# Layer-0 node stage of a graph network: the root on ScalarE with a Newton step on VectorE, x added on TensorE, GpSimd idle

### What does this kernel compute?

```python
def _layernorm(x, axis=-1, eps=1e-05):
    m = jnp.mean(x, axis=axis, keepdims=True)
    v = jnp.var(x, axis=axis, keepdims=True)
    return (x - m) / jnp.sqrt(v + eps)

def _L0_gnn_ref(x, edge_index, W1, b1, gamma, beta, W2, b2, eps):
    agg = jax.ops.segment_sum(x[src], dst, num_segments=N)
    h = (1.0 + eps) * x + agg
    h = h @ W1.T + b1
    mean = jnp.mean(h, axis=0)
    var = jnp.mean(jnp.square(h - mean), axis=0)
    h = gamma * (h - mean) * jax.lax.rsqrt(var + BN_EPS) + beta
    h = jax.nn.relu(h)
    return h @ W2.T + b2

x = _layernorm(x + _L0_gnn_ref(x, ...), axis=-1)      # this is x1 in the kernel
```

### What was edited?

The reciprocal root of the variance comes from ScalarE's square root, VectorE's reciprocal and one Newton step, for two groups (128x8 values) at a time. x is added into PSUM by a float32 product with the identity; y stays in PSUM (four banks) and is read there by the statistics and by the scaling. VectorE scales the last tile. GpSimd has nothing to do in this stage. The lags grow: VectorE's and ScalarE's loops reach back nine groups. The class `Norm`, its helpers and GpSimd's loop go; these removals, semaphores and buffers are left out of the diff below.

```diff
-def nodes0(nc, sem, NG, group, geometry, x, agg, x1, eps1, half, root_d, ident, W1T, W2T, bn_scale, bn_shift,
-           onesB, b2_3):
+def nodes0(nc, sem, NG, group, geometry, x, agg, x1, eps1, ident, W1T, W2T, bn_scale, bn_shift, onesB,
+           b2_3):
+    assert NG % 2 == 0
     with ExitStack() as part:
         def sb(name, shape, dt=F32):
             return part.enter_context(nc.sbuf_tensor(name, shape, dt))
 
...
-        turned, lin1, lin2 = ps("n0_turned"), ps("n0_lin1"), ps("n0_lin2")
-        n1 = Norm(part, nc, sem, "n0_norm")
+        turned, lin1, y_p = ps("n0_turned", 2), ps("n0_lin1", 2), ps("n0_y", S)
...
+                dve.memset(stat[:], 1.0).then_inc(cleared, 1)
+                dve.wait_ge(cleared, 1)
+
+                def pair(j, u, lag):
+                    jb, ub, gb = back(j, u, lag)
+                    k = jb * (U // 2) + ub // 2
+                    return ub, gb, k
 
                 def body(j, u):
                     g = j * U + u
-                    jb, ub, gb = back(j, u, 4)
-                    jc, uc, gc = back(j, u, 5)
+                    jb, ub, gb = back(j, u, 9)
+                    if works(gb, NG):
+                        p, t = geometry(gb)
+                        r, s = turn_of(jb, ub)
+                        dve.wait_ge(o_ready, gb + 1)
+                        if late(r):
+                            dve.wait_ge(x1_out[s], r * 16)
+                        dve.tensor_scalar(o[0:p, s, t - 1, :], rows(gb, ub, p, t)[:, t - 1, :],
+                                          rstd[0:p, ub, t - 1:t], shift[0:p, ub, t - 1:t], ALU.mult, ALU.add)\
+                           .then_inc(o_last_ready, 1)
+                    if u % 2 == 0:
+                        ub, gb, k = pair(j, u, 8)
+                        if works(gb, NG):
+                            v = slice(ub, ub + 2)
+                            dve.wait_ge(deviation_ready, k + 1)
+                            dve.reciprocal(guess[:, v], deviation[:, v]).then_inc(guess_ready, 1)
+                            dve.wait_ge(guess_ready, k + 1)
+                            dve.tensor_tensor(square[:, v], guess[:, v], guess[:, v], ALU.mult).then_inc(square_ready, 1)
+                            dve.wait_ge(square_ready, k + 1)
+                            dve.scalar_tensor_tensor(out=error[:, v], in0=square[:, v], scalar=-0.5 / D,
+                                                     in1=spread[:, v], op0=ALU.mult, op1=ALU.mult)\
+                               .then_inc(error_ready, 1)
+                            dve.wait_ge(error_ready, k + 1)
+                            dve.scalar_tensor_tensor(out=rstd[:, v], in0=error[:, v], scalar=1.5, in1=guess[:, v],
+                                                     op0=ALU.add, op1=ALU.mult).then_inc(rstd_ready, 1)
+                            dve.wait_ge(rstd_ready, k + 1)
+                            dve.scalar_tensor_tensor(out=shift[:, v], in0=both[:, v, :, 0], scalar=-0.5,
+                                                     in1=rstd[:, v], op0=ALU.mult, op1=ALU.mult)\
+                               .then_inc(shift_ready, 1)
+                    jb, ub, gb = back(j, u, 6)
+                    if works(gb, NG):
+                        p, t = geometry(gb)
+                        dve.wait_ge(y_ready, gb + 1)
+                        y = rows(gb, ub, p, t)
+                        for c in range(t):
+                            last = dve.bn_stats(stat[0:p, ub, c, :], y[:, c, :])
+                        last.then_inc(stat_ready, 1)
+                    if u % 2 == 1:
+                        ub, gb, k = pair(j, u, 7)
+                        if works(gb, NG):
+                            v = slice(ub, ub + 2)
+                            dve.wait_ge(stat_ready, gb + 2)
+                            dve.tensor_tensor(gap[:, v], stat[:, v, :, 1], stat[:, v, :, 4], ALU.subtract)\
+                               .then_inc(sums_ready, 1)
+                            dve.tensor_tensor(both[:, v], stat[:, v, :, 1:3], stat[:, v, :, 4:6], ALU.add)\
+                               .then_inc(sums_ready, 1)
+                            dve.wait_ge(sums_ready, 2 * k + 2)
+                            dve.scalar_tensor_tensor(out=gap2[:, v], in0=gap[:, v], scalar=D / 4.0, in1=gap[:, v],
+                                                     op0=ALU.mult, op1=ALU.mult).then_inc(gap2_ready, 1)
+                            dve.wait_ge(gap2_ready, k + 1)
+                            dve.scalar_tensor_tensor(out=spread[:, v], in0=both[:, v, :, 1], scalar=D * LN_EPS,
+                                                     in1=gap2[:, v], op0=ALU.add, op1=ALU.add)\
+                               .then_inc(spread_ready, 1)
...
-                        dve.tensor_tensor(y[0:pb, s, 0:tb], lin2[0:pb, ub % 2, 0:tb * D].rearrange(
-                            "p (t d) -> p t d", d=D), xs[0:pb, ub, 0:tb], ALU.add).then_inc(y_ready, 1)
...
             @block.scalar
             def _(act):
                 def body(j, u):
-                    j, u, g = back(j, u, 1)
+                    jb, ub, g = back(j, u, 2)
                     if works(g, NG):
                         p, t = geometry(g)
+                        r, s = turn_of(jb, ub)
                         act.wait_ge(turned_ready, g + 1)
-                        r, s = turn_of(j, u)
                         if late(r):
                             act.wait_ge(lin1_ready, g - S + 1)
-                        act.activation(hT[:, s, 0:t * p], turned[:, u % 2, 0:t * p], ACT.Copy)\
+                        act.activation(hT[:, s, 0:t * p], turned[:, ub % 2, 0:t * p], ACT.Copy)\
                            .then_inc(hT_ready, 1)
-                    jb, ub, gb = back(j, u, 5)
-                    if works(gb, NG):
-                        p, t = geometry(gb)
+                    jb, ub, g = back(j, u, 4)
+                    if works(g, NG):
+                        p, t = geometry(g)
                         r, s = turn_of(jb, ub)
+                        act.wait_ge(lin1_ready, g + 1)
+                        if late(r):
+                            act.wait_ge(y_ready, g - S + 1)
+                        act.activation(rT[:, s, 0:t * p], lin1[:, ub % 2, 0:t * p], ACT.Relu,
+                                       bias=bn_shift[:], scale=bn_scale[:]).then_inc(rT_ready, 1)
+                    jb, ub, g = back(j, u, 8)
+                    if works(g, NG):
+                        p, t = geometry(g)
+                        r, s = turn_of(jb, ub)
+                        act.wait_ge(shift_ready, jb * (U // 2) + ub // 2 + 1)
                         if late(r):
                             act.wait_ge(x1_out[s], r * 16)
-                        norm_apply_act(act, n1, o[:, s], y[:, s], p, t, ub, gb, o_ready)
-                    jb, ub, gb = back(j, u, 1)
-                    if works(gb, NG):
-                        p, t = geometry(gb)
-                        act.wait_ge(lin1_ready, gb + 1)
-                        r, s = turn_of(jb, ub)
-                        if late(r):
-                            act.wait_ge(lin2_ready, gb - S + 1)
-                        act.activation(rT[:, s, 0:t * p], lin1[:, ub % 2, 0:t * p], ACT.Relu,
-                                       bias=bn_shift[:], scale=bn_scale[:]).then_inc(rT_ready, 1)
-                    jb, ub, gb = back(j, u, 6)
-                    if works(gb, NG):
-                        p, t = geometry(gb)
-                        act.wait_ge(o_ready, gb + 1)
-                        act.wait_ge(o_last_ready, gb + 1)
-                        act.dma_start(group(x1, gb), o[0:p, ub % S, 0:t]).then_inc(x1_out[ub % S], 16)
-
-                walk(act, NG, 7, body)
-                for s in range(S):
-                    act.wait_ge(x1_out[s], len(range(s, NG, S)) * 16)
+                        y = rows(g, ub, p, t)
+                        for c in range(t - 1):
+                            last = act.activation(o[0:p, s, c, :], y[:, c, :], ACT.Identity,
+                                                  bias=shift[0:p, ub, c:c + 1], scale=rstd[0:p, ub, c:c + 1])
+                        last.then_inc(o_ready, 1)
+                    if u % 2 == 1:
+                        jb, ub, g = back(j, u, 7)
+                        if works(g, NG):
+                            v = slice(ub, ub + 2)
+                            act.wait_ge(spread_ready, jb * (U // 2) + ub // 2 + 1)
+                            act.activation(deviation[:, v], spread[:, v], ACT.Sqrt, scale=1.0 / D)\
+                               .then_inc(deviation_ready, 1)
+                    jb, ub, g = back(j, u, 9)
+                    if works(g, NG):
+                        p, t = geometry(g)
+                        act.wait_ge(o_ready, g + 1)
+                        act.wait_ge(o_last_ready, g + 1)
+                        act.dma_start(group(x1, g), o[0:p, ub % S, 0:t]).then_inc(x1_out[ub % S], 16)
+
```

(98 more changed lines are left out.)

### Where does the old version spend its time?

How to read it: one execution, slowest core, us unless ns; L and a number is a source line. 1 busy time by engine, 2 the same in 40 slices (tenths; PEclk the granted TensorE clock), 3 DMA queues, 4 the chain that set the end, 5 groups by cost and what they waited for, 6 DMA issues and landing times. The chain is left out here.

```text
span 4826.3 us, 80110 instructions
## 1 busy us (share of the span) xinstructions
PE 4029.2 (83%) x20337; PEld 2838.7 (59%) x20337; DVE 2603.0 (54%) x7776; ACT 2217.7 (46%) x4505; POOL 3687.9 (76%) x4373
## 2 busy tenths in 40 slices
PE   3455366668999799888898988857999999999997
PEld 2444355555666488877888887843444444444443
DVE  2211132227999633333323333337888888888887
ACT  0111000006888633222222222215888888888887
POOL 5777777776999877777777777746777777777777
PEclk7655576669999899999989999978999999999999
DMA  5963398877888644343343443313443434334342
GB/s 198 348 213 100 110 324 282 290 249 244 287 286 287 208 132 125 124 126 117 125 126 115 126 126 116 125 58 126 136 136 133 139 133 137 135 135 139 131 139 84
DMA packets 481208, 804.83 MB, mean 167 GB/s; under 512 B 130264, under 2 KB 143156, under 8 KB 481112
## 3 DMA queue, kind: packets, MB, share of 16 engines
q1 hardware_dynamic: 371358, 607.81, 37.5%
q0 software_dynamic: 63168, 117.46, 8.3%
q10 hardware_dynamic: 46586, 78.43, 4.7%
HBM read 530.15 MB, written 285.15 MB: 169 GB/s over the span
## 5 line engine op out<-in xcount | busy, mean ns | idle before, releaser
L842 POOL TENSOR_TENSOR n_norms_root<-n_norms_spread,half 128x12 f32<-128x12 f32 x205 | 467.6, 2281 | 351.4 <-DVE n_norms_spread L832 351.2
L1647 PE MATMUL n_lin_p<-n_hT,Wf_s 128*128 128x512 f32 x1568 | 704.9, 592 | 1.9 <-ACT n_hT L1669 1.9
L1627 PE MATMUL n_lin_p<-n_act_T,Wf_s 128*128 128x512 f32 x1568 | 703.4, 591 | 3.5 <-DVE n_wT L1703 3.5
L1683 ACT ACTIVATE n_act_T<-n_lin_p,bf_col 128x512 f32<-128x512 f32 (+1 forms) x784 | 537.1, 686 | 289.7 <-PE n_lin_p L1647 287.8
L329 POOL DMA_INDIRECT l_rows<-in_x,idx_cols x392 | 397.2, 1013 | 155.0 <-issue 152.9
L329 POOL DMA_INDIRECT e_xs<-x,e_idx x392 | 403.2, 1029 | 125.2 <-issue 117.6
L324 POOL DMA_INDIRECT agg<-l_sums_back,idx_cols x392 | 404.4, 1032 | 119.5 <-issue 113.7
L706 PE MATMUL l_G<-l_h 128*128 128x129 f32 x1564 | 322.1, 378 | 199.2 <-DVE l_h L638 198.8
L1426 POOL DMA_INDIRECT e_xd<-x,e_idx x392 | 393.8, 1004 | 119.6 <-issue 119.6
L324 POOL DMA_INDIRECT agg<-e_att,e_idx x392 | 390.0, 995 | 124.1 <-issue 119.1
L1647 PEld LDWEIGHTS n_lin_p<-n_hT,Wf_s 128*128 128x128 f32 x1568 | 283.4, 191 | 283.3 <-issue 280.8
(11 more groups left out here) (233 smaller groups left out, 9877.1 us busy)
## 6 DMA issues: line engine op xcount, KB each, us to landing
n_agg<-agg SPq DMA_DIRECT2D x390, 256.0 KB, 3.5
agg<-zeros SPq DMA_DIRECT2D x50, 1000.0 KB
l_x<-in_x SPq DMA_DIRECT2D x195, 256.0 KB, 4.2
l_agg<-agg SPq DMA_DIRECT2D x195, 256.0 KB, 4.0
n_x<-in_x SPq DMA_DIRECT2D x195, 256.0 KB, 3.1
x<-n_o ACTq DMA_DIRECT2D x195, 256.0 KB
e_x_rows<-x SPq DMA_DIRECT2D x195, 256.0 KB
skipped<-e_skip SPq DMA_DIRECT2D x195, 256.0 KB, 3.4
```

The source lines that it names most:

```text
L842: pool.tensor_tensor(n.root[:, u], n.spread[:, u], by_kind(half), ALU.pow).then_inc(n.root_ready, 1)
L1627: mm = pe.matmul(lin2_p[:, 0:t * p], Wf2_s[:, f, :], act_T[:, ub % 2, f, 0:t * p], start=(f == 0), stop=(f == F - 1))
L1647: pe.matmul(lin1_p[:, f, 0:t * p], Wf1_s[:, f * D:(f + 1) * D], hT[:, ub % S, 0:t * p], start=True, stop=True).then_inc(lin1_ready, 1)
L1683: act.activation(act_T[:, ub % 2, f, 0:t * p], lin1_p[:, f, 0:t * p], ACT.Gelu, bias=bf1_col[:, f:f + 1]).then_inc(gelu_ready, 1)
```

### How long did it take before?

| | before |
|---|---|
| time, median of 3 runs | 4835.35 us (4832.68 to 4837.05) |
| profiled execution: time | 4828.07 us |
| profiled execution: span | 4826.3 us |
| mean granted TensorE clock | 0.878 |
| busy, TensorE (PE) | 4029.2 us, 83% |
| busy, VectorE (DVE) | 2603.0 us, 54% |
| busy, ScalarE (ACT) | 2217.7 us, 46% |
| busy, GpSimd (POOL) | 3687.9 us, 76% |

### What was expected?

The prediction took a full TensorE to bound the changed stage: 196 x (3.53 - 2.74) = 155 us, plus some 5 us for the deeper pipeline's end, 4835 + 160 = 4995 us, range 4960 to 5045.

### What happened to the run time?

The kernel now needs 3.4% more time.

| | before | after |
|---|---|---|
| time, median (4 runs each) | 4836.20 us (4832.68 to 4840.67) | 5001.34 us (4996.14 to 5004.44) |
| ratio to before, 95% interval | | 1.0344 (1.033 to 1.0357) |
| profiled execution: time, span | 4828.07 us, 4826.3 us | 4996.14 us, 4993.2 us |
| node stage ends: next stage's first index copy starts | 1663.55 us | 1824.78 us |

A forecast was written before the change was run, and what follows sets the result against it.

The forecast's parts named there:

- two engines were full and the change empties only one: Stage turning layer 0's sums into x1: GpSimd busy 97.02 and TensorE 99.71 of 100 us; only GpSimd is emptied.
- W1 needs only 0.86 us of its 0.99, and 0.13 us of each period was waiting: TensorE's W1 product, priced from the last stage's float32 row: floor 2.61 us of the 2.74 us period.
- the new product costs 0.86 us: x through the identity on TensorE: one more float32 product of 512 columns, 0.86 us added to each period.
- the predicted period, 3.53 us: TensorE's period per group after the change, used in 196 x (3.53 - 2.74) = 155 us.
- a floor that was too low: TensorE's new floor per group, with W1 at 0.86 us: 2.61 + 0.86 = 3.47 us.
- a ceiling that kept W1's 0.99: TensorE's new period if W1's old waiting stays: 3.60 us.
- VectorE's load stays and the longer lags leave room for the root's chain: Newton step roughly replaces VectorE's lost work; VectorE and ScalarE stay below 3.5 us a group, lags fit the root's chain.
- a hidden wait as large as the product could take it in: Rival: TensorE's row hides waits on GpSimd that absorb the product, 2.6 us a group, 4808 us; chance of faster 0.03.
- the pipeline's end costs some 5 us more: End of the deeper pipeline in the changed stage: some 5 us added to the 155 us of longer periods.

### Why was the prediction right, but for two terms?

The main cause of the measured outcome: adding x by the identity is one more float32 product of 512 columns on TensorE, which was full before. It lengthens each of 196 periods from 2.74 to 3.56 us, 161 us against the 165 us by which the kernel became slower. Taken out of the kernel after, it gives the time of before (4830 us against 4834); put into the kernel before by itself, it gives nearly the whole loss (4993 us).

- *That two engines were full and the change empties only one* held. GpSimd was busy for 97 of 100 us in this stage and TensorE for 99.7. With GpSimd's power left out of the kernel before, GpSimd fell to 69 of 100 us and the kernel gained 8 us.
- *That W1 needs only 0.86 us of its 0.99, and 0.13 us of each period was waiting* was wrong; this is the step that failed. The 0.86 us came from four float32 products in a row in the last stage, none of them next to a bfloat16 one. In front of the bfloat16 bias, W1 took 0.96 us in each kernel that kept TensorE full, also where GpSimd was relieved. The waiting was 0.03 us there, and 0.04 to 0.05 us over the whole period: 2.74 against 2.69 us with GpSimd's power left out and 2.70 us with the identity product left out of the kernel after. So the floor before was about 2.70 us, not 2.61.
- *That the new product costs 0.86 us* held as a net cost: 3.56 - 2.70 = 0.86 us against the kernel without it, and 0.82 us against the period before, which had the 0.04 us of waiting in it. From its own start to W2's it takes 0.96 us, but W2's interval shrank from 0.99 to 0.90 us, as the product now has W2's place behind the bias; the prediction didn't foresee this shift. That the predicted period, 3.53 us, came within 0.03 us is partly luck: it lay midway between a floor that was too low and a ceiling that kept W1's 0.99.
- *That VectorE's load stays and the longer lags leave room for the root's chain* held. VectorE's work is 2.58 us a group before and after. TensorE's matmuls show no idle time before them in the stage; with the identity product left out the same chain and lags run at 2.70 us.
- *That a hidden wait as large as the product could take it in* did not happen; the product came on top.
- *That the pipeline's end costs some 5 us more* was not borne out; the prediction took the figure from no row. The stretch behind the stage's last transposes did grow, from 19.2 to 23.6 us, as they now run further ahead of W2. But from its first transposes to the next stage's first index copy the stage as a whole grew by 157.2 us in the traces, no more than the 161 us of its longer periods, so filling and draining the deeper pipeline cost nothing on balance. The other 9.7 us between the two spans lie outside the stage: it begins 4.0 us later, and what follows takes 5.7 us more. That the sum came so near to the measured 165 us with these 5 us in it is luck too.

The Trainium skill, "FP8 and Floating Point Precision", section "TensorE Precision Notes", says that true float32 takes four passes through the array. Its page "TensorE: Matmul & The Clock Gate", section "Back-to-back issue gap", gives N / 2.4 + 2.5 ns as the gap of an isolated matmul at the full clock, and about 131 ns for 512 columns in a stream; estimates from four passes are 4 x 0.216 = 0.86 us and 4 x 0.131 = 0.52 us. The trace agrees with the first even for products in a row in the last stage (0.86 us at a granted clock of 1.00), and not with the second. Beside the bfloat16 bias the trace shows 0.96 us, and there the measurement decides.

### What carries over to other kernels?

When two engines are both full, freeing one is worth only the gap between them: here 0.04 us a period, or 8 us of 4834. Before an elementwise addition goes to TensorE as a product with the identity, look whether TensorE has room in that stage; in float32, 512 columns cost 0.86 us net there, against 0.69 us of VectorE. And price an instruction from rows in which it has the same neighbours: W1, priced from a row of float32 products, took 0.10 us more in front of the bfloat16 bias.

### What did the runs show of the hardware that wasn't expected?

In a row of float32 products, each of the two instructions of a 512-column product starts 0.43 us after the one before it, and float32 transposes behind the row start as promptly. The kernel before in its last stage, the last two instructions of the row and the transposes:

```profile
4005.53 0.59 PE L1647 MATMUL n_lin_p<-n_hT,Wf_s 128*128 128x512 f32 x1
4005.96 0.59 PE L1647 MATMUL n_lin_p<-n_hT,Wf_s 128*128 128x512 f32 x1
4006.39 0.60 PE L1618 MATMUL n_zT_p<-ident,n_z 128*128 128x128 f32 x4
```

Beside the bias, two intervals are some 0.10 us longer. The two instructions of the identity product behind the bias, then of W1 ahead of the next bias, in the kernel after:

```profile
1400.42 0.70 PE L987 MATMUL n_y<-n_x,ident 128*128 128x512 f32 x1
1400.96 0.59 PE L987 MATMUL n_y<-n_x,ident 128*128 128x512 f32 x1
1402.71 0.59 PE L977 MATMUL n_lin<-n_hT,W1T 128*128 128x512 f32 x1
1403.14 0.59 PE L977 MATMUL n_lin<-n_hT,W1T 128*128 128x512 f32 x1
```

The identity's second instruction comes 0.54 us after its first, and W2 follows that one after 0.42 us (1401.38). W1's second comes after 0.43 us, and the bias (1403.67) 0.53 us behind it. So the extra time stands on both sides of the bias, and not where the identity product meets W2; before, W2 stood behind the bias and bore it, with 0.99 us in place of 0.90. The bias differs from its neighbours in its type and in its three rows; which of the two matters, and what in TensorE it is, was not tried.

The square root also brought two loads of ScalarE's function tables, 1.28 us each, which the kernel before doesn't have: one ahead of the stage's first square root (at 1126.8 us of the span) and one ahead of the next stage's first exponential (at 1868.0 us), with none between the groups.

The stages behind the changed one, which the change doesn't touch, also grew by 5.7 us in the traces, from the first index copy to the end of the span: 4826.3 - 1663.55 = 3162.7 us before and 4993.2 - 1824.78 = 3168.4 us after. In the first of them GpSimd issues two gathers and a write by index. The same tile `e_idx` in both traces, first before, then after: count, minimum, median and maximum in ns, first and last start.

```profile
L329 POOL DMA_INDIRECT e_xs<-x,e_idx x392: 1012/1016/1152, 1664.6 to 3176.3; - x196
L1426 POOL DMA_INDIRECT e_xd<-x,e_idx x392: 992/997/1176, 1666.0 to 3177.6; - x196
L324 POOL DMA_INDIRECT agg<-e_att,e_idx x392: 977/989/1127, 1727.6 to 3213.3; - x196
```

```profile
L328 POOL DMA_INDIRECT e_xs<-x,e_idx x392: 1022/1027/1161, 1825.8 to 3344.2; - x196
L1375 POOL DMA_INDIRECT e_xd<-x,e_idx x392: 1003/1007/1169, 1827.2 to 3345.6; - x196
L323 POOL DMA_INDIRECT agg<-e_att,e_idx x392: 974/979/1033, 1889.3 to 3378.7; - x196
```

At the median the gathers take 11 and 10 ns more and the write 10 ns less, 392 x 0.011 = 4.3 us more of GpSimd's time in all; from the first index copy to the last write the stage takes 4.2 us more. With the identity product left out of the kernel after, and with x added by VectorE there, the gathers' medians are 1027 and 1007 ns as well; with the identity product alone in the kernel before they are 1019 and 1000 ns. So the longer gathers go with the rest of the change, not with the product; their cause stays open. With the product left out of the kernel after, what follows the stage took 3169.3 us (4827.2 - 1657.9), 6.6 us more than before; that would explain why that kernel gained only 4 us where its period alone gives 8, but it was not tested by itself.

GpSimd's power of 128x4 values took 1259 ns on average, the product of two constants in its place 587 ns; ScalarE's square root of 128x8 values took 209 ns.
